# Routing a mixture of experts in two halves, with rows in grains of 256, in a three-block transformer kernel

### What does this kernel compute?

```python
shared = new_gelu(xf @ Wfc_s + bfc_s) @ Wproj_s + bproj_s
logits = xf @ Wr
topk_p, topk_i = top_k(softmax(logits), 2)     # 2 of 8 experts for a row
topk_p = topk_p / sum(topk_p)
for e in range(8):
    routed += (new_gelu(xf @ Wfc[e] + bfc[e]) @ Wproj[e] + bproj[e]) * gate[:, e:e+1]
return shared + routed
```

### Which lines change?

- Jobs are made of grains of 256 slots. For each half, experts get whole jobs of 512 slots and, where needed, one grain; two grains share one of four **pair jobs**, with two experts' weights, six matmuls of 256 columns where a whole job has three of 512. A half has 20 jobs (4 of them pairs, 16 whole) with 24 entries of the table, a layer 40.
- The head goes over the first 8 tiles only, and choice and slots over the first half.
- The other half's routing goes beside the jobs. In iteration i (0 to 7) VectorE takes tile 8+i's statistics; POOL scales it between scatters of the first half, one tile before each scatter k = 3, 8, ... 38; VectorE waits for tile 7+i's scale and makes a shift of it; ScalarE normalises tile 6+i; TensorE transposes and scores it in the next two iterations. The steps of choice and slots are dealt out to iterations 14 to 21 (`ROUTING_STEPS`), counting to iteration 16 and placing to 18 of TensorE.
- The scratch of the second half's routing, a third buffer for up weights and a second for down weights lie in the first half of xn, so what uses them waits for all scatters of the first half.
- In layer 0 the head rounds and splits the shared weights only; the experts' follow in iterations 5 to 13. The clears are split by halves: SP issues the first half's behind the shared weights, the second half's behind two experts' weights.
- The second half's scatters wait for the second half's slots.

The diff, cut to its core:

```diff
-MOST = TOKENS // JOB
-HALF_JOBS = MOST + NE - 1
+GRAIN = JOB // 2
+MOST = TOKENS // 2 // GRAIN
+PAIR_JOBS = NE // 2
+HALF_JOBS = -(-(TOKENS // GRAIN + NE - 1) // 2)
+ENTRIES = HALF_JOBS + PAIR_JOBS
...
+ROUTE, PLACE = 12, 42
+HALF_TILES = TILES // 2
+UP_SETS, STAGES = 3, 3
+TURN_AT, SPLIT_AT, COUNT_AT, PLACE_AT = 3, 4, 16, 18
+ROUTING_STEPS = {14: 7, 15: 7, 17: 1, 19: 12, 20: 12, 21: 12}
...
+    order = list(shared)
+    for half in range(2):
+        for i, pair in enumerate(pairs[half]):
+            order += [pair] + whole[half][3 * i:3 * i + 3]
+        order += whole[half][3 * PAIR_JOBS:]
```

```diff
+        sp.wait_ge(table_done, 2 * job["layer"] + job["half"] + 1)
+        for at, s in enumerate(job["sets"]):
+            e = sp.value_load(table[0:1, job["entry"] + at:job["entry"] + at + 1], min_val=1, max_val=NE)
+            if s >= UP_SETS:
+                sp.wait_ge(gelu_done, CH * (users[s - UP_SETS][0]["n"] + 1))
+            if s % UP_SETS == 2:
+                sp.wait_ge(scattered[0], norms_over(job["layer"])["scattered"])
+                sp.wait_ge(x_turned, norms_over(job["layer"])["turned"])
...
+    def score_rows(pe, layer, t):
+        pe.wait_ge(xf_done, TILES * layer + t + 1)
+        if t == HALF_TILES:
+            pe.wait_ge(route, PLACE * 2 * layer + ROUTE + 3)
+        for j in range(SUB):
+            cols = slice((SUB * (t % HALF_TILES) + j) * NE, (SUB * (t % HALF_TILES) + j + 1) * NE)
+            last = pe.matmul(logits_ps[:, cols], xf[t % 2 if t < HALF_TILES else 1][:, j * P:(j + 1) * P], wr[:], start=True, stop=True)
+        last.then_inc(logits_done, 1)
+
+    def count_rows(pe, q):
+        chosen = chosen_of(q)
+        pe.wait_ge(loaded_const, 16 * (q // 2 + 1))
+        pe.wait_ge(route, PLACE * q + ROUTE)
+        for e in range(NE):
+            last = pe.matmul(counts_ps[:, e:e + 1], chosen[:, e, :], ones[:, 0:1], start=True, stop=True)
+        last.then_inc(counted, 1)
+
+    def place_rows(pe, q):
+        chosen, ahead = chosen_of(q), ahead_of(q)
+        pe.wait_ge(route, PLACE * q + ROUTE + 2)
+        pe.matmul(total_ps, ones[0:BLOCKS, :], counts[0:BLOCKS, :], start=True, stop=True).then_inc(totalled, 1)
+        pe.matmul(turn_ps, before, chosen.rearrange("p e c -> p (e c)"), start=True, stop=False)
+        pe.matmul(turn_ps, ones[0:BLOCKS, :], ahead.rearrange("p e c -> p (e c)"), start=False, stop=True).then_inc(placed, 1)
+
...
+    def tensor_between(pe, layer, i):
+        t = HALF_TILES + i - TURN_AT
+        if HALF_TILES <= t - 1 < TILES:
+            score_rows(pe, layer, t - 1)
+        if HALF_TILES <= t < TILES:
+            turn_rows(pe, layer, t)
+        if i == COUNT_AT:
+            count_rows(pe, 2 * layer + 1)
+        if i == PLACE_AT:
+            place_rows(pe, 2 * layer + 1)
```

```diff
-                bank = up_ps[c % UP_RING]
-                hi, lo = (part[:, c * P:(c + 1) * P] for part in parts)
-                pe.matmul(bank, hi, x_hi[:], start=True, stop=False)
-                pe.matmul(bank, hi, x_lo[:], start=False, stop=False)
-                pe.matmul(bank, lo, x_hi[:], start=False, stop=True).then_inc(up_done, 1)
+                for cols, parts in zip(shares(job), weights):
+                    bank = up_ps[c % UP_RING][:, cols]
+                    hi, lo = (part[:, c * P:(c + 1) * P] for part in parts)
+                    pe.matmul(bank, hi, x_hi[:, cols], start=True, stop=False)
+                    pe.matmul(bank, hi, x_lo[:, cols], start=False, stop=False)
+                    last = pe.matmul(bank, lo, x_hi[:, cols], start=False, stop=True)
```

```diff
+    def scalar_between(act, layer, i):
+        t = HALF_TILES + i - 2
+        if HALF_TILES <= t < TILES:
+            act.wait_ge(shift_done, HALF_TILES * layer + t - HALF_TILES + 1)
+            for j in range(SUB):
+                act.activation(xn[:, SUB * t + j, :], x[:, SUB * t + j, :], ACT.Identity, bias=shifted[t % 2][:, j:j + 1],
+                               scale=rstd[t % 2][:, j:j + 1]).then_inc(xn_done, 1)
+        t = HALF_TILES + i - TURN_AT - 1
+        if HALF_TILES <= t < TILES:
+            take_turned(act, layer, t)
+        if layer == 0 and 1 <= i - SPLIT_AT < EX:
+            round_weights(act, i - SPLIT_AT)
...
+    def vector_between(dve, layer, i, routing):
+        t = HALF_TILES + i
+        if t < TILES:
+            row_stats(dve, layer, t)
+        if HALF_TILES < t <= TILES:
+            dve.wait_ge(rstd_done, TILES * layer + t)
+            if t > HALF_TILES + 2:
+                dve.wait_ge(xn_done, SUB * (TILES * layer + t - 2))
+            dve.scalar_tensor_tensor(shifted[(t - 1) % 2][:], mv[(t - 1) % 2][:, :, 0], -1.0, rstd[(t - 1) % 2][:], ALU.mult, ALU.mult)\
+               .then_inc(shift_done, 1)
+        if layer == 0 and 2 <= i - SPLIT_AT < EX + 1:
+            split_weights(dve, i - SPLIT_AT - 1)
+        for _ in range(ROUTING_STEPS.get(i, 0)):
+            next(routing, None)
+
```

```diff
+        if half:
+            dve.wait_ge(scattered[0], norms_over(layer)["scattered"])
+            dve.wait_ge(x_turned, norms_over(layer)["turned"])
+            dve.wait_ge(slots_done, q)
+        else:
...
+        dve.wait_ge(logits_done, TILES * layer + HALF_TILES * (half + 1))
+        dve.tensor_copy(logits[:].rearrange("p n e -> p (n e)"), logits_ps).then_inc(route, 1)
+        yield
...
+        dve.tensor_tensor(gap[:, half * HALF:(half + 1) * HALF], best[1][:], best[0][:], ALU.subtract).then_inc(gap_done, 1)
+        yield
+
+        base += ROUTE
+        dve.wait_ge(counted, q + 1)
+        dve.tensor_copy(counts[0:BLOCKS, :], counts_ps).then_inc(route, 1)
+        spread = [BLOCKS, NE, BLOCKS]
+        dve.tensor_tensor(ahead, counts_ps.unsqueeze(2).to_broadcast(spread), before[0:BLOCKS, 0:BLOCKS].unsqueeze(1).to_broadcast(spread),
+                          ALU.mult).then_inc(route, 1)
+        yield
+        dve.wait_ge(totalled, q + 1)
+        dve.tensor_copy(total[:], total_ps).then_inc(route, 1)
+        yield
...
+        dve.tensor_tensor(beyond, beyond, shift[:].unsqueeze(2).to_broadcast(by_column), ALU.mult).then_inc(route, 1)
+        yield
+        dve.wait_ge(route, base + 27)
+        dve.tensor_tensor(slot_part, slot_part, beyond, ALU.add).then_inc(route, 1)
+        yield
+        dve.wait_ge(route, base + 28)
+        dve.tensor_tensor(slot_part, slot_part, chosen, ALU.mult).then_inc(route, 1)
+        yield
+        dve.wait_ge(route, base + 29)
+        dve.tensor_reduce(slot_f[:], slot_part.rearrange("p e c -> p c e"), AX.X, ALU.add).then_inc(route, 1)
+        yield
+        dve.wait_ge(route, base + 30)
+        dve.tensor_copy(slot[:, half * BLOCKS:(half + 1) * BLOCKS], slot_f[:]).then_inc(slots_done, 1)
```

```diff
-    def pool_scatter(pool, layer):
-        pool.wait_ge(slots_done, layer + 1)
-        pool.wait_ge(xn_done, BLOCKS * (layer + 1))
+    def pool_scatter(pool, q):
+        layer, half = q // 2, q % 2
+        pool.wait_ge(slots_done, q + 1)
+        pool.wait_ge(xn_done, SUB * (TILES * layer + HALF_TILES * (half + 1)))
         if layer == 0:
-            pool.wait_ge(cleared, 16 * JOBS)
-        for half in range(2):
-            for k in range(BLOCKS):
-                pool.indirect_dma_start(m["x_slot_rows"][half], slots_of(half, k), xn[:, half * HALF + k // 2, :], None)\
-                    .then_inc(scattered[half], 16)
-        pool.wait_ge(gap_done, layer + 1)
-        pool.tensor_tensor(egap[:], euler[:], gap[:], ALU.pow).then_inc(egap_done, 1)
+            pool.wait_ge(cleared[half], 16 * HALF_JOBS)
+        for k in range(BLOCKS):
+            if half == 0 and k % 5 == 3 and k // 5 < HALF_TILES:
+                row_scale(pool, layer, HALF_TILES + k // 5)
+            pool.indirect_dma_start(m["x_slot_rows"][half], slots_of(half, k), xn[:, half * HALF + k // 2, :], None)\
+                .then_inc(scattered[half], 16)
+        rows = slice(half * HALF, (half + 1) * HALF)
+        pool.wait_ge(gap_done, q + 1)
+        pool.tensor_tensor(egap[:, rows], euler[:, rows], gap[:, rows], ALU.pow).then_inc(egap_done, 1)
 
```

More of the change, by code:

```diff
@@ L70, in ffn_programs, with set_users, down_schedule @@
+def set_users(jobs):
+    return {s: (job, i) for job in jobs for i, s in enumerate(job["sets"])}
+def down_schedule(jobs):
+    users, slots, last = set_users(jobs), {}, -1
+    for s, (job, i) in sorted(users.items()):
+        free = users[s - 2][0]["n"] + 2 if s >= 2 else 0
+        at = min(max(job["n"], free, last + (i > 0)), job["n"] + 1)
+        assert at >= free
+        slots.setdefault(at, []).append(s)
+        last = at
+    return slots
 def ffn_programs(nc, m):
@@ L89, in ffn_programs @@
     veps, rstd = sb("veps", [P, SUB]), [sb(f"rstd{i}", [P, SUB]) for i in range(2)]
+    shifted = [sb(f"shifted{i}", [P, SUB]) for i in range(2)]
+    logits = sb("logits", [P, HALF, NE])
     gap, egap1 = sb("gap", [P, BLOCKS]), sb("egap1", [P, BLOCKS])
[L91 to L94, removed]
@@ L95, in ffn_programs @@
[L95 to L96 removed]
```

(34 more changed lines are left out.)

609 lines of the change are left out of this document (326 added, 283 removed).

### Where does the old version spend its time?

The page is one execution under the profiler, slowest core; times in us unless marked ns, Lnnn a source line. Parts: engine busy times, 40 slices in busy tenths (PEclk is TensorE's granted clock), DMA queues, the critical chain, the costliest instruction groups (busy, mean ns, idle before and its releaser), DMA issues.

```text
span 1617.8 us, 31349 instructions
## 1 busy us (share of the span) xinstructions
PE 1414.1 (87%) x10792; PEld 1102.2 (68%) x10792; DVE 1136.0 (70%) x2292; ACT 1017.4 (63%) x1765; POOL 942.4 (58%) x742
## 2 busy tenths in 40 slices
PE   5689899999996799999999999677999999999700
PEld 4668788888884566666666666576877888887500
DVE  7767666667884688888777777576776666788522
ACT  3145478888884477777777777313556888878600
POOL 3168888405661388888565555534877850377176
PEclk9999999999998699999999999758999999999955
DMA  9801256556662646445444443000115655566522
GB/s 264 266 33 42 85 185 201 167 167 192 197 200 91 188 149 174 150 147 170 135 135 142 137 143 106 9 1 23 41 44 189 210 180 157 180 199 199 150 78 74
DMA packets 244702, 226.53 MB, mean 140 GB/s; under 512 B 31809, under 2 KB 188737, under 8 KB 244545
## 3 DMA queue, kind: packets, MB, share of 16 engines
q1 hardware_dynamic: 179584, 166.83, 32.6%
q0 software_dynamic: 16384, 33.59, 7.5%
q10 hardware_dynamic: 48576, 24.12, 5.0%
HBM read 85.34 MB, written 90.70 MB: 109 GB/s over the span
## 4 chain that ended last, share of the span: by engine, by line
PE 40%; issue 9%; POOL 7%; ACT 5%; DVE 4%; DMA 1%; POOLq 0%; DVEq 0%; ACTq 0%; SPq 0%
PE psum L851 5%; POOL x_slots L652 5%; PE psum L832 5%; PE psum L866 3%; PE psum L313 3%; ACT ret_absed L1001 2%; PE psum L315 2%; PE psum L314 2%; PE psum L296 2%; PE psum L295 2%; PE psum L294 2%; PE psum L906 2%; POOL ring L663 2%; PE psum L239 2%; DVE ret_f L1115 1%
## 5 line engine op out<-in xcount | busy, mean ns | idle before, releaser
L663 POOL DMA_INDIRECT ring<-y_slots,slot x256 | 279.1, 1090 | 303.6 <-DMA y_slots<-ffn_y_rows 198.1
L652 POOL DMA_INDIRECT x_slots<-ffn_xn,slot x256 | 323.5, 1263 | 147.5 <-issue 77.4
L598 DVE TENSOR_TENSOR ffn_h_lo<-ffn_h,ffn_h_hi 128x1024 fp32r<-128x1024 f32 x248 | 304.0, 1226 | 8.6
L385 ACT ACTIVATE ffn_h<-psum,ffn_bias_up 128x512 f32<-128x512 f32 x368 | 236.4, 682 | 6.0
L588 DVE TENSOR_TENSOR ffn_x_lo<-psum,ffn_x_hi 128x512 fp32r<-128x512 f32 x124 | 85.8, 692 | 205.6 <-ACT ffn_x_hi L367 205.4
L1261 POOL TENSOR_TENSOR ret_ssum<-ret_ssum,ret_power 128x32 f32<-128x32 f32 x32 | 174.4, 5449 | 42.5 <-DVE ret_ssum L1169 42.3
L1145 DVE TENSOR_TENSOR ret_masked<-psum,ret_mask 128x512 f32<-128x512 f32 x256 | 174.8, 683 | 23.4 <-PE psum L832 18.5
L1001 ACT ACTIVATE ret_absed<-ret_masked 128x1536 f32<-128x1536 f32 x128 | 190.1, 1485 | 1.5 <-PE psum L866 0.4
L596 DVE CAST ffn_h_hi<-ffn_h 128x1024 fp32r<-128x1024 f32 x248 | 171.2, 690 | 7.7 <-PE psum L315 7.5
L995 ACT ACTIVATE ret_masked<-psum 128x256 f32<-128x256 f32 x256 | 96.9, 380 | 105.4 <-DVE ret_masked L1145 105.0
L313 PE MATMUL psum<-ffn_h_hi,ffn_w_down 128*128 128x512 f32 x368 | 152.3, 414 | 5.9 <-issue 5.5
(11 more groups left out here) (155 smaller groups left out, 3059.7 us busy)
## 6 DMA issues: line engine op xcount, KB each, us to landing
qk_copies<-ret_parts SPq DMA_DIRECT2D x128, 256.0 KB
ret_qk<-qk_copies SPq DMA_DIRECT2D x32, 1024.0 KB, 5.6
ffn_xj<-x_slots SPq DMA_DIRECT2D x92, 256.0 KB
ffn_w_up<-w_hi SPq DMA_DIRECT2D x92, 256.0 KB
ffn_w_up<-w_lo SPq DMA_DIRECT2D x92, 256.0 KB
y_slots<-ffn_y_rows ACTq DMA_DIRECT2D x92, 256.0 KB, 3.3
x_slots<-ffn_y_rows SPq DMA_DIRECT2D x46, 256.0 KB, 3.5
x_slots<-ffn_xn,slot POOLq DMA_INDIRECT x256, 2.7
```

What stands on the lines that cost most here:

```text
L385: act.activation(h[2 * (n % 2) + c // 2][:, (c % 2) * JOB:(c % 2 + 1) * JOB], up_ps[c % UP_RING], ACT.Gelu_apprx_tanh, bias=bias[:, c:c + ...
L598: dve.tensor_tensor(h_lo[s][:], buf[:], h_hi[s][:].bitcast(F32), ALU.subtract).then_inc(lo_done, 1)
L652: pool.indirect_dma_start(m["x_slot_rows"][half], slots_of(half, k), xn[:, half * HALF + k // 2, :], None)\
L663: pool.indirect_dma_start(ring[:, k % G_RING, :], None, m["y_slot_rows"][half], slots_of(half, k % BLOCKS))\
```

### What were the times without the change?

| | us |
|---|---|
| median of three executions | 1620.77 |
| the profiled execution | 1619.65 |
| its span, first to last instruction | 1617.8 |
| TensorE busy in the span | 1414.1 (87%) |
| VectorE busy | 1136.0 (70%) |
| ScalarE busy | 1017.4 (63%) |
| POOL busy | 942.4 (58%) |

### What was predicted before the run?

POOL's scatter stream was taken to end last at the border between shared and routed jobs, TensorE bounding the jobs themselves. Terms -60.1 + 40.4 + 3.6 = -16.1 us gave 1605 us from a median of 1620.77; range 1572 to 1644.

### Did it help?

The edit saved 2.5% of the run time.

The kernel after took 1578.57 us (median of four executions, 1576.14 to 1586.06), the kernel before 1619.99 us beside it: the ratio is 0.9749 [0.9735, 0.9763], 41.4 us less. The forecast was 1605, 16 us less: the sign was right and the range (1572 to 1644) holds the time, but the gain is two and a half times the forecast.

The account below looks back on a forecast made before the run.

Parts of the forecast that it names:

- the bound and its place: Border between shared and routed jobs: POOL's scatter stream already ends last, TensorE waiting 5.90 us for the first routed load.
- T0: Moment the first job's x is split: forecast 54.0 us in layer 0 (35.3 earlier), 24.8 us earlier in layer 1.
- 64 x 1.263 + 15 x 1.4 = 102: POOL's 64 first-half scatters: 1.263 us each plus 1.4 us lost per job, 102 us, carried over from before.
- The cause given for it: Scatters beside jobs: stretching laid to the casts, which are made in every job whatever happens.
- The rule's rival, 1643: POOL's row scales: held by VectorE's two-input subtractions, up to 1.2 us per operation, 19 us a layer; chance 0.08.
- POOL unhindered: Scatters beside jobs: no stretching, 1.27 us each, 24 us a layer less, 1557 us; chance 0.12.
- Routing chain: First routed turn to the second half's slots being known, on VectorE beside the jobs: 62 us.
- Pairs: Pair jobs: ScalarE's extra activations and second weight placing cost 0.8 us a pair, bounds 0 and 2.
- The rest: From job 36's x_hi to the last x_hi, 19 jobs of 6.49 us plus extras: 135.5 us.
- The clock: Shared jobs 3 to 8: idling drops TensorE to 1.2 GHz, 38 us a layer, 1681 us; chance 0.05.
- -60 + 44: Whole kernel: -60.1 us from the earlier T0, plus 40.4 and 3.6 us in later stretches, sum -16.1 us.
- The prediction's 1574: Whole kernel: same mechanism with no added routing cost, slots known at T0+172, gives 1574 us.

Follow-up runs that it names:

- the added jobs: Kernel after with two more whole jobs at the end of the first half in each layer (its last job done three times): 1584.97 us, 0.9775.
- the earlier steps: Kernel after with the second half's placing at job 17 instead of 18 and routing steps moved to where their inputs are ready: 1555.47 us, 0.9601.

### Why was the prediction right, and where not?

*Right: the bound and its place.* The first routed turn and job 36 are set by POOL's stream; VectorE waits for each scale; TensorE waits before job 36 for the load of x; of the removed jobs, those of the first half bring next to nothing (shown for two of the three in each layer, which cost 2.7 and 4.1 us when put back). The windows, the added jobs and the earlier steps show these points.

*T0.* In layer 0 exact, by two errors that cancel, so by luck: the head took 34.7 instead of 33.0 us, the choice 19.25 instead of 21 (its parts add up to 20.4). In layer 1 the head is 19.6 us shorter, as forecast; the choice took 19.25 again, and from the last x_hi to the head it was 1.1 us less: together 2.9 better.

*The step that failed: "64 x 1.263 + 15 x 1.4 = 102".* The 1.4 us per job was read from one stretch of before and carried over as a constant. It is a sum of holds, each as long as what is left of the VectorE instruction in which a scatter begins. In before the phase of the two streams (where in a job a scatter begins) was steady: four scatters filled a job of 6.49 us, two of them in subtractions (30 of the first 64 over 1.2 us). After, jobs take 7 us, five scatters fit into many, and often only one is caught: 28 and 26 of 64 in the first halves, 21 and 24 in the second. The four terms for 64 scatters, forecast as 102, 102, 98 and 98 us, measured 98.5, 96.2, 94.2 and 96.1 (the first two are 117.6 and 116.5 us less the waits for tile 8's statistics, 8.19 and 9.38, and 10.9 for the scales): 15 us less in all. In the second half of layer 0 the loss was (94.2 - 63 x 1.263 - 0.96) / 13.4 jobs = 1.0 us a job, not 1.4. The scales gave 3 us more, at 1.25 us each instead of 1.55, but for one in each layer; the waits took 2 us more than the forecast 7.8, and landing and loading 2.3. That makes the 13.7 us of the two stretches.

*The cause given for it was wrong too.* The prediction put the stretching down to the casts; the holds are almost all the subtraction's. The trace of before has it already: 116 of its 256 scatters began within a subtraction and were 0.60 us late on average, 7 within a cast and 0.16 late. The prediction named the rule that says so (the Trainium skill, SBUF — State Buffer, section Who interferes with whom: a VectorE instruction with two SBUF inputs contends with a GpSimd instruction that reads SBUF, for a port that they share, under an exclusive lock) and set it aside because the scales of the earlier trace rows were never slow. Those scales ran in the heads, where VectorE makes no subtraction of h; the scatters of the earlier trace rows were already being held. Eight of the powers did overlap a weight split with two inputs, but each of them had begun some 0.54 us before the split did, as here on POOL and VectorE of before:

```profile
14.29 1.01 POOL L638 TENSOR_TENSOR ffn_rstd<-ffn_veps,half_neg 128x4 f32<-128x4 f32 x1
...
14.83 1.22 DVE L463 TENSOR_TENSOR w_lo<-ffn_h,w_hi 128x1024 fp32r<-128x1024 f32 x1
```

The runs agree with the rule: 0.6 to 0.7 us per scatter caught, and in the kernel after one scale operation beside a subtraction took 1.06 us instead of 0.21 (at 75.70 us above). They also show holds by instructions with one SBUF input, by casts and by those that read PSUM beside it. The rule's rival, 1643, did not come: of the 32 scale operations of after between scatters, one in each layer was held.

*The rival "POOL unhindered"* had about the right size of prize and the wrong condition. With the subtraction in two pieces the kernel takes 1547 us (forecast for that case: 1557), but nothing in the change itself frees POOL.

*Routing chain.* Forecast 62 us (its terms add up to 61.4), measured 59.9 and 57.6: 6.5 us of the 26. Its two waits on VectorE came out longer, 4.25 and 4.16 us in place of 3.5 and 2, so other terms were too large; which, was not separated. *Pairs:* 0.8 us forecast, 2.5 measured for a group that begins with one, above the upper bound of 2. The rest still came out at 134.5 and 135.8 against 135.5, so its other terms were too large by about as much: luck. The 2.2 us of the tail were not looked into. *The clock:* 0.99 and 0.96 in the shared stretches; that rival is out.

*Why a few us in each term moved the result so far:* the forecast was a small difference, -60 + 44, and of the steps that make up the 44 all but one came out smaller, by up to 5 us each; four of them rest on the same stream of scatters with the same 1.4. The prediction's 1574 is near the result by luck: it came from leaving out the routing's added cost, 16 us a layer, of which the measured chains saved only 2.1 and 4.4.

### What carries over to other kernels?

Where GpSimd issues many short transfers beside VectorE, look at which VectorE instruction each one begins in: the longest ones cost most, and cutting them into pieces can free the stream although VectorE does more work (31 us here, for one line of the kernel). A loss per job that comes from the phase of two streams is no constant; when a change moves the pace of one stream, give that term a range of its own. And an operation is evidence against interference only if it began while the instruction in question was running.

### What did the runs show that was not expected?

A scatter is held not by subtractions alone. The casts hold it as they do, until about 0.12 us before they end. So do instructions that read PSUM beside SBUF, until about 0.24 us before (0.32 us late with 0.56 left), though 11 scatters of after that began in the first 0.09 us of one were at most 0.08 us late. A scatter that has run for 0.05 us or more is not held by the next instruction. So two instructions of 689 ns in place of one of 1226 bring the scatters' mean from 1205 to 1066 ns.

Some kernels in which held scatters set the moment of job 36 vary more from run to run: 1576 to 1586 for after, 1579 to 1590 with two jobs more, against 1546 to 1549 with the split and 1618.8 to 1621.6 before. With four executions of each this is a hint. That the phase of the two streams differs between executions would explain it; this was not tried.
